# Ordered first loads, earlier Wo and w2 loads, LN2 by halves, and constant matmuls among the first row blocks

**Profile.** How to read it: one execution, slowest core, us unless ns; L and a number is a source line. 1 busy time by engine, 2 the same in 40 slices (tenths; PEclk the granted TensorE clock), 3 DMA queues, 4 the chain that set the end, 5 groups by cost and what they waited for, 6 DMA issues and landing times.

```text
span 1848.7 us, 25806 instructions; the slowest of 8 cores (1838.0 to 1848.7 us)
## 1 busy us (share of the span) xinstructions
PE 1756.0 (95%) x8588; PEld 822.8 (45%) x8756; DVE 808.9 (44%) x1233; ACT 412.3 (22%) x596; POOL 436.3 (24%) x468
## 2 busy tenths in 40 slices
PE   3889999999999999969999999999999998999999
PEld 2444444444444444424444444444444443444444
DVE  3653554444444457757732222222222258581001
ACT  2443333333333333412221111111111110000000
POOL 0003444444344445600012222222222211000000
PEclk9999999999999999979999999999999999999999
DMA  9532113111311133383254344374343419469321
GB/s 220 169 93 49 24 24 69 24 26 33 73 30 24 24 69 69 80 196 136 92 104 79 69 84 76 69 135 88 71 87 72 71 21 166 107 139 167 93 86 46
DMA packets 27487, 155.01 MB, mean 84 GB/s; under 512 B 3296, under 2 KB 3552, under 8 KB 12768
## 3 DMA queue, kind: packets, MB, share of 16 engines
q0 software_dynamic: 12672, 102.80, 31.5%
q1 hardware_dynamic: 14688, 50.56, 8.0%
HBM read 239.36 MB, written 16.78 MB: 139 GB/s over the span
## 4 chain that ended last, share of the span: by engine, by line
PE 87%; DMA 6%; DVE 2%; issue 2%; ACT 2%; DVEq 1%; POOL 0%; SPq 0%; ACTq 0%; POOLq 0%
PE PS L712 32%; PE PS L521 17%; PE PS L745 15%; PE PS L510 10%; PE PS L668 5%; PE PS L637 3%; DMA xin<-xt 3%; DMA wo<-wo 2%; PE PS L606 1%; PE PS L608 1%; DMA w2s<-w 1%; ACT xhat L786 1%; PE PS L572 0%; PE PS L653 0%; PE PS L561 0%
## 5 line engine op out<-in xcount | busy, mean ns | idle before, releaser
L712 PE MATMUL PS<-xqfm,slab 128*128 128x512 bf16 x2759 | 605.4, 379 | 3.0
L712 PEld LDWEIGHTS PS<-xqfm,slab 128*128 128x128 bf16 x2816 | 275.5, 98 | 331.9 <-issue 0.6
L521 PE MATMUL PS<-lnx,wqk 128*128 128x512 bf16 x1505 | 347.8, 379 | 1.4
L745 PE MATMUL PS<-w2s,arena 128*128 128x512 bf16 x1380 | 305.6, 381 | 8.8 <-DMA w2s<-w 7.1
L1043 DVE TENSOR_TENSOR ut<-PS,rt 128x512 f32<-128x512 f32 x88 | 60.9, 692 | 409.9 <-PE PS L712 409.9
L510 PE MATMUL PS<-wv_sb,lnx 128*128 128x512 bf16 x998 | 231.7, 381 | 2.0 <-DMA wv_sb<-wv 0.6
L521 PEld LDWEIGHTS PS<-lnx,wqk 128*128 128x128 bf16 x1536 | 149.3, 98 | 170.8
L463 POOL TENSOR_TENSOR sqacc<-sqacc,sq 128x512 f32<-128x512 f32 x86 | 108.4, 1260 | 464.8 <-ACT sq L829 464.8
L745 PEld LDWEIGHTS PS<-w2s,arena 128*128 128x128 bf16 x1408 | 138.3, 98 | 175.9 <-issue 12.3
L404 POOL TENSOR_TENSOR csum<-csum,eb 128x512 f32<-128x512 f32 (+3 forms) x112 | 126.3, 1128 | 273.1 <-ACT eb L807 271.5
L807 ACT ACTIVATE eb<-PS 128x1024 bf16<-128x1024 f32 x192 | 154.9, 808 | 93.5 <-DVE PS L958 72.4
(11 more groups left out here) (114 smaller groups left out, 1177.4 us busy)
## 6 DMA issues: line engine op xcount, KB each, us to landing
slab<-w POOLq DMA_DIRECT2D x44, 1024.0 KB, 8.4
w2s<-w POOLq DMA_DIRECT2D x16, 1408.0 KB, 20.6
wqk<-wqk POOLq DMA_DIRECT2D x16, 1024.0 KB, 8.3
xin<-xt SPq DMA_DIRECT2D x15, 1024.0 KB, 10.1
wo<-wo POOLq DMA_DIRECT2D x4, 2048.0 KB, 16.8
x1s<-xt SPq DMA_DIRECT2D x8, 1024.0 KB, 5.2
x1sp<-x1s SPq DMA_DIRECT2D x8, 1024.0 KB, 4.3
ot<-x1sp SPq DMA_DIRECT2D x32, 256.0 KB, 5.3
```

What stands on the lines that cost most here:

```text
L521: ins = t.matmul(bank(pb), wqk[a % 2][:, w0 + c * 128:w0 + c * 128 + 128], lnx[:, c * T + b * 512:c * T + b * 512 + 512], start=(c == 0), ...
L712: ins = t.matmul(bank(b0 + x), slab[fb % 4][:, x * D + c * 128:x * D + c * 128 + 128], xqfm[:, c * TQ + hf * 512:c * TQ + hf * 512 + 512], ...
L745: ins = t.matmul(bank(b), arena[:, f * TQ + hf * 512 + j * 128:f * TQ + hf * 512 + j * 128 + 128], w2s[slot][:, (f % 11) * 512:(f % 11) * ...
```

**Old kernel.**

| | before |
|---|---|
| time, median of 3 runs | 1853.29 us (1849.89 to 1855.72) |
| time of the profiled execution | 1850.28 us |
| its span, slowest core (core 6) | 1848.7 us; the other cores 1838.0 to 1848.6 |
| TensorE matmuls busy | 1756.0 us (95%) |
| VectorE, ScalarE, GpSimd busy | 808.9, 412.3, 436.3 us |
| mean granted TensorE clock, by core | 0.989 to 0.993 |
| chain that ended last | TensorE 87%, DMA 6%, VectorE 2%, ScalarE 2%, issue 2% |

**Task.**

```python
def attn(x, Wq, Wk, Wv, Wo):        # B, T, D = 4, 2048, 2048
    q, k, v = heads(x @ Wq), heads(x @ Wk), heads(x @ Wv)
    scores = einsum('bthd,bshd->bhts', q, k) * tril(ones(T, T))
    a = softmax(scores / T ** 0.5, axis=-1)
    return einsum('bhts,bshd->bthd', a, v).reshape(B, T, D) @ Wo

def quant(x):
    s = 127.0 / clip(max(abs(x), axis=-1), 1e-5, None)
    return clip(round(x * s), -128, 127) / s

def ffn(x, w13, w2, norm_w):
    x1, x3 = split(einsum('bsd,fd->bsf', quant(x), w13), 2, axis=-1)
    gated = square(relu(x1)) * x3
    return einsum('bsh,dh->bsd', quant(rmsnorm(gated, norm_w, 1e-5)), w2)

x = x + attn(layernorm(x), Wq, Wk, Wv, Wo)
x = x + ffn(layernorm(x), w13, w2, norm_w)
```

**Patch.**

- Block 0 of the rows is loaded by two queues, SyncE's and ScalarE's; all later blocks are loaded by GpSimd's queue, in one order with Wv and the first Q/K weights, into eight buffers instead of three. Small tiles move to other places for that. A K or Q tile of head 0 no longer has its own wait for the evictions.
- 88 matmuls on constants (`keep_running`) write to a bank that nobody reads: 40 ahead of the first transposes, 18 behind them, 18 within the first V projection, 12 ahead of the transposes of block 2.
- The list of filling tiles and their share per step change: four units now stand in the last step of a head. `head_out(h, 0)` moves to the next head's first step.
- wo2 and wo3 are loaded behind step 2 of the last head, and x1s tiles 0 to 2 at other points.
- The order of the first eight Wo tiles changes. LN2's normalised row is made in two halves; scaling moves from ScalarE to VectorE and is joined with the rounding; transposes follow two row tiles behind. `xqfm` is laid out by halves.
- The load of w2 piece (0, 0, 1) starts at the end of the first half's last w13 tile; the residual loads of the last stage wait for `v_q`.

```diff
 MAIN = []
 for _h in range(H):
-    m = []
+    m = [("K", _h, 1)]
     if _h % 4 == 0:
         m.append(("S", _h // 4, 0))
-    m += [("K", _h, 1), ("K", _h, 3)]
+    m.append(("K", _h, 3))
...
-WO = [(0, 0), (0, 1), (1, 0), (1, 1), (0, 2), (0, 3), (1, 2), (1, 3)]
+WO = [(0, 0), (0, 1), (1, 0), (1, 1), (0, 2), (1, 2), (0, 3), (1, 3)]
 WO += [(_t, _e) for _t in range(2, NQB) for _e in range(4)]
 WO_DONE = [1 + max(n for n in range(len(WO)) if WO[n][0] == _t) for _t in range(NQB)]

+WO_SCALE = [7, 9] + WO_DONE[2:]
...
-        upto = [k * total // FILL for k in range(FILL + 1)]
+        upto = [k * (total - 4) // FILL for k in range(FILL + 1)] + [total]
     else:
         own = 2 * UNITS["K"]
-        upto = [k * own // 3 for k in range(3)] + [own + k * (total - own) // 8 for k in range(9)]
-    return [upto[k + 1] - upto[k] for k in range(FILL)] + [0]
+        upto = [k * own // 3 for k in range(3)] + [own + k * (total - own) // 8 for k in range(9)] + [total]
+    return [upto[k + 1] - upto[k] for k in range(NS)]
...
-    xin = [place(f"xin{i}", (68 + 8 * i) * KIB, D, F32) for i in range(3)]
+    xin = [place(f"xin{i}", o * KIB, D, F32)
+           for i, o in enumerate((68, 76, 84, 132, 140, 178, 186, 194))]
...
-    x1s = [place(f"x1s{i}", (148 + 8 * i) * KIB, D, F32) for i in range(3)]
+    x1s = [place(f"x1s{i}", o * KIB, D, F32) for i, o in enumerate((148, 164, 156))]
...
-        for e in range(4):
-            sy.dma_start(xin[0][:, e * 512:e * 512 + 512], xt_d[0:128, e * 512:e * 512 + 512]
-                         ).then_inc(d_x0[e], 16)
-        for b in range(1, NB):
-            if b >= 3:
-                sy.wait_ge(a_xh, b - 2)
-            if b == 4:
-                sy.dma_start(identf[:], id_d[:]).then_inc(d_const, 16)
-                sy.dma_start(masks[:], mask_d[:]).then_inc(d_const, 16)
-                sy.dma_start(nw[:], nw_d[:]).then_inc(d_const, 16)
-            sy.dma_start(xin[b % 3][:], xt_d[b * 128:(b + 1) * 128, :]).then_inc(d_x[b % 3], 16)
-
-        sy.wait_ge(p_pj, last_index("K", H - 1) + 1)
-        for tc in range(2):
-            sy.dma_start(x1s[tc][:], xt_d[tc * 128:(tc + 1) * 128, :]).then_inc(d_xr[tc], 16)
-        sy.wait_ge(p_s, H * NS)
+        sy.dma_start(xin[0][:, 0:1024], xt_d[0:128, 0:1024]).then_inc(d_x0[0], 16)
+        sy.wait_ge(a_xh, 8)
+        sy.dma_start(identf[:], id_d[:]).then_inc(d_const, 16)
+        sy.dma_start(masks[:], mask_d[:]).then_inc(d_const, 16)
+        sy.dma_start(nw[:], nw_d[:]).then_inc(d_const, 16)
+
+        sy.wait_ge(p_pj, last_index("K", H - 2) + 1)
+        sy.dma_start(x1s[0][:], xt_d[0:128, :]).then_inc(d_xr[0], 16)
+        sy.wait_ge(p_s, (H - 1) * NS)
+        sy.wait_ge(g_sum, 2 * acc_count((H - 1) * NS + 1, 0))
+        sy.dma_start(x1s[1][:], xt_d[128:256, :]).then_inc(d_xr[1], 16)
+        sy.wait_ge(d_wo[3], 16)
         sy.dma_start(x1s[2][:], xt_d[256:384, :]).then_inc(d_xr[2], 16)
         for tc in range(NQB):
             sy.wait_ge(v_wo, WO_DONE[tc])
             sy.dma_start(x1sp_d[tc * 128:(tc + 1) * 128, :], x1s[tc % 3][:]).then_inc(d_sp[tc % 3], 16)
             if tc + 3 < NQB:
-                sy.wait_ge(a_y, tc + 1)
+                sy.wait_ge(a_y, 2 * tc + 2)
                 sy.wait_ge(d_sp[tc % 3], 16 * (tc // 3 + 1))
                 sy.dma_start(x1s[tc % 3][:], xt_d[(tc + 3) * 128:(tc + 4) * 128, :]
                              ).then_inc(d_xr[tc % 3], 16)

         for i in range(3):
             sy.wait_ge(d_sp[i], 16 * len(range(i, NQB, 3)))
-        sy.wait_ge(p_f, 2 * NT)
+        sy.wait_ge(v_q, 24)
         for p in range(NPASS):
             for i in range(8):
                 e, tc = out_tile(8 * p + i)
...

     @blk.gpsimd
     def gpsimd_program(g):
-        g.dma_start(identb[:], id_d[:]).then_inc(d_constb, 16)
-        for q in range(4):
+        def load_x(b):
+            if b >= 8:
+                g.wait_ge(a_xh, b - 7)
+            g.dma_start(xin[b % 8][:], xt_d[b * 128:(b + 1) * 128, :]).then_inc(d_x[b % 8], 16)
+
+        def load_wv0(q):
             g.dma_start(wv[:, q * 2048:(q + 1) * 2048],
                         wv_d[0][:, q * 2048:(q + 1) * 2048]).then_inc(d_wv0[q], 16)
+
+
+        g.dma_start(identb[:], id_d[:]).then_inc(d_constb, 16)
+        load_x(1)
+        for q in range(3):
+            load_wv0(q)
+        load_x(2)
+        load_wv0(3)
+        load_x(3)
+        load_x(4)
         g.dma_start(wqk[0][:], wqk_d[0]).then_inc(d_wqk[0], 16)
-        g.wait_ge(p_pj, 8)
+        for b in range(5, NB):
+            load_x(b)
         g.dma_start(wqk[1][:], wqk_d[1]).then_inc(d_wqk[1], 16)
         g.wait_ge(p_pj, last_index("V", 0) + 1)
         g.dma_start(wv[:], wv_d[1]).then_inc(d_wv, 16)
...
                 g.dma_start(wo[0][:], wo_d[0]).then_inc(d_wo[0], 16)
             for k in range(4):
                 column_sums(h, k)
+                if h == H - 1 and k == 2:
+                    g.wait_ge(p_pj, last_index("K", h) + 1)
+                    g.dma_start(wo[2][:], wo_d[2]).then_inc(d_wo[2], 16)
+                    g.dma_start(wo[3][:], wo_d[3]).then_inc(d_wo[3], 16)
             if h >= 1:
                 g.wait_ge(p_z, 2 * h - 1)
             g.wait_ge(g_sum, 2 * acc_count(h * NS + NS, 0))
...
             g.wait_ge(p_pj, last_index("K", h) + 1)
             if h + 2 < H:
                 g.dma_start(wqk[h % 2][:], wqk_d[h + 2]).then_inc(d_wqk[h % 2], 16)
-            elif h == H - 1:
-                g.dma_start(wo[2][:], wo_d[2]).then_inc(d_wo[2], 16)
-                g.dma_start(wo[3][:], wo_d[3]).then_inc(d_wo[3], 16)
             for k in range(5, NS):
                 column_sums(h, k)
         g.wait_ge(p_z, 2 * H)
...
                     g.dma_start(slab[nxt % 4][:], w13_d[nxt]).then_inc(d_w13[nxt % 4], 16)
             if t in (40, 44):
                 el = (t - 40) // 4
-                g.wait_ge(v_xq, 2 * NQB)
                 for i in range(3):
                     g.wait_ge(d_sp[i], 16 * len(range(i, NQB, 3)))
                 load_w2(0, el, 0)
+            if t == LAST_OF_HALF[0]:
+                g.wait_ge(p_f, 2 * t + 2)
+                load_w2(0, 0, 1)

         g.wait_ge(p_f, 2 * NT)
-        load_w2(0, 0, 1)
         load_w2(0, 1, 1)
         load_w2(0, 1, 2)
         g.wait_ge(p_st, 2)
...
                 else:
                     t.wait_ge(v_ev, 2 * b + 2)
                 for c in range(DC):
+                    if (a, b, c) == (0, 0, 12):
+                        keep_running(18)
                     if a == 0 and c % 4 == 0:
                         t.wait_ge(d_wv0[c // 4], 16)
                     ins = t.matmul(bank(pb), lnx[:, c * T + b * 128:c * T + b * 128 + 128],
...
             t.matmul(bank(4 + half), onesb[:], zhi[half][:], start=True, stop=False)
             t.matmul(bank(4 + half), onesb[:], zlo[half][:], start=False, stop=True).then_inc(p_z, 1)

+        def keep_running(count):
+
+            for _ in range(count):
+                t.matmul(bank(3), onesb[:], cntb[:, 0:512], start=True, stop=True)
+
         def transposes1(b):
+            if b == 0:
+                t.wait_ge(d_constb, 16)
             t.wait_ge(a_xh, b + 1)
             if b >= 2:
                 t.wait_ge(v_ev, 2 * b - 2)
...
                                       xhat[b % 2][:, c * 128:c * 128 + 128], identb[:])
                 ins.then_inc(p_t, 1)

-        t.wait_ge(d_constb, 16)
         t.wait_ge(v_const, 1)
+        keep_running(40)
         transposes1(0)
+        keep_running(18)
         n = 0
         for b in range(NB):
+            if b == 1:
+                keep_running(12)
             if b + 1 < NB:
                 transposes1(b + 1)
             for _ in PRE[b]:
...
                                    stop=(last and x == 1))
                 ins.then_inc(p_pv, 1)

-        def transposes2(tc):
-            t.wait_ge(v_xqr, tc + 1)
+        def transposes2(tc, halves=(0, 1)):
             if tc >= 2:
                 t.wait_ge(v_xq, 2 * tc - 2)
             else:
                 t.wait_ge(v_z, 2 * H)
-            for half in range(2):
+            for half in halves:
+                t.wait_ge(v_xqr, 2 * tc + half + 1)
                 bo = (4 + 2 * (tc % 2) + half) * 1024
                 for i in range(8):
                     c = half * 8 + i
...
         output(3, 0, DC - 1)
         for n, (tc, e) in enumerate(WO):
             output(n, DC - 1 if n < 4 else 0, DC)
-            if 1 <= tc < NQB - 1 and n + 1 == WO_DONE[tc]:
-                transposes2(tc - 1)
+            if tc >= 2 and n + 1 == WO_DONE[tc]:
+                transposes2(tc - 2)

         def stats_transposes(hf, b0):
             t.wait_ge(v_mx, LAST_OF_HALF[hf] + 1)
...
             for x in range(2):
                 for c in range(DC):
                     ins = t.matmul(bank(b0 + x), slab[fb % 4][:, x * D + c * 128:x * D + c * 128 + 128],
-                                   xqfm[:, c * TQ + hf * 512:c * TQ + hf * 512 + 512],
```

(90 more changed lines are left out.)

**Effect.** Run time went down by 3.2%.

| | before | after |
|---|---|---|
| time | 1854.24 us (1849.89 to 1855.72, 4 executions) | 1793.26 and 1793.52 us |
| ratio after / before, 95% interval | | 0.9676 (0.9647 to 0.9704) |
| spans of the cores | 1838.0 to 1848.7 us | 1790.3 to 1791.5 us |
| mean granted clock, by core | 0.989 to 0.993 | 0.999 to 1.000 |

Two of four executions after the change had one die at a mean granted clock of 0.89 to 0.94 and took 1975.4 and 1919.6 us; they are left out of the comparison.

The account below looks back on a forecast made before the run. The prediction took TensorE, busy for 95% of the span, to bound the kernel, so only pauses and half-clock stretches could be won. Its terms, 14 - 1 + 12 + 2 + 4 = 31 us, gave 1822 us, between 1809 and 1838.

Parts of the forecast that it names:

- the first row blocks: First stage: ordered loads and eight buffers cut TensorE's pauses, clock stays up, 14 us gained; constant matmuls cost 1.
- Wo and LN2: Wo and LN2 stage: sooner Wo loads and a row scale two row tiles behind gain 12 of at most 18 us.
- w2: Start of the w2 stage: of TensorE's 7.1 us wait only 2 us are gained, as core 1 waits for VectorE instead.
- the heads: Last step of each head: four filling matmuls gain 4 us of TensorE's 11.7 us wait for exponentials.
- The limit of 18 us: Wo and LN2 stage: the most that the change could gain there, 18 us.
- the discount for VectorE's extra pass over each row: Wo and LN2 stage: 12 us expected of at most 18, because VectorE gets one more pass over each row.
- The strongest way to the other side: Row loads: GpSimd's one queue moves about 205 GB/s instead of 249, TensorE starves, about 1862 us; chance of slower 0.03.

**Why the prediction was wrong.**

It forecast 1822 us, between 1809 and 1838, 31 us less than before, from four terms: 13 us from the first row blocks, 12 from Wo and LN2, 2 from w2 and 4 from the heads. Measured were 1793.4 us, 61 us less. The direction was right and one term of four was sized rightly. The main cause of the outcome is that nearly all pauses of TensorE behind the first stage went away, and with them most stretches at half clock (1.2 GHz): behind the row blocks the listed pauses fell from 40.2 us on the slowest core before to 6.0 us on the slowest core after. Between the same events of these two cores the heads took 17.4 us less (654.2 to 636.8), Wo and LN2 18.5 us less (131.8 to 113.3), the w2 stage 9.2 us less (320.9 to 311.7) and the row blocks 13.2 us less (130.4 to 117.2).

- **The row blocks: 13 forecast, 13.2 measured, partly by luck.** The prediction held that ordered loads would cut TensorE's pauses from 39 to 42 us down to 26, that a clock that stays up would give 2 us more, and that the matmuls on constants would cost 1; it wrote 14 and not 15 to 18 for the first two. The main part held: without the 88 constant matmuls, on the same core, the pauses were 28.6 us against 40.0 before. The two small terms came to nothing: without the constants the granted clock fell to 0.70 between 30 and 40 us, and yet the stage ended at 117.1 us on average, against 117.2 with them (1794.05 us in all, against 1793.4). Data set the pace there, so a faster TensorE only waited. The 13.2 us are also those of the core that had been slowest in this stage; the average of the eight cores is 9.3 us. The fear that one queue of GpSimd would move the rows too slowly, 205 GB/s and 1862 us in all, did not come true: the DMA engines moved 227 GB/s between 30 and 40 us and 335 GB/s between 40 and 50 us. The Trainium skill, "DMA: Bandwidth & Descriptors", section "Issuing engines are not separate DMA queues", says that DMAs run on the same 16 DMA engines whichever engine issued them; the trace is in line with it, as loads issued nearly all by GpSimd kept these engines busy for 0.98 to 1.03 of every window of 10 us between 20 and 80 us.

- **The heads: wrong by 13 us, the largest miss.** The prediction took 4 us for the share of the 11.7 us wait for exponentials that four filling matmuls in a head's last step would remove, and gave no price to the waits for VectorE's sums (4.2 us in 3 pauses). The failed step is pricing a wait by a fraction of its idle time. With the filling share alone put back, the kernel took 1803.21 us, 9.8 more, and 7.1 us of waiting for exponentials in 15 pauses returned. With the output of the first half alone put back into its own head's last step it took 1798.99 us, 5.6 more, and 4.2 us of waiting for VectorE's sums returned. With all three edits of the heads undone it took 1811.64 us, 18.2 more. The 22 pauses of the kernel before, 15.9 us, became 3 of 2.5 us, and each had cost more than its idle time: 0.16 us for the matmul that would have overlapped the next. That makes 13.4 + 3.1 = 16.5 of the 17.4 us. A lower clock was no part of it on the slowest core of the kernel before, where it was 1.00 in every 20 us of the heads.

- **w2: wrong by 7 us, a misread releaser.** The prediction held that the 7.1 us wait for the w2 load was mostly not to be won, because another core, core 1, stood 5.3 us on VectorE's rounded rows at that place, as if a second limit lay close behind. There was none. With only that load put back to its late place, the kernel took 1801.60 us, 8.2 more, and every core paused again; seven cores named the load, among them core 1 (3.3 us, all for the load). On core 3, which named only VectorE, VectorE rounded its rows at the same pace as in the changed kernel, where TensorE waited for none of them. In the kernel before four of the eight cores had named VectorE, for 4.2 to 7.8 us, where the others named the load for 4.0 to 8.4 us. What tells the two apart in a timeline is which row TensorE needs next, and when VectorE had finished it.

- **Wo and LN2: mis-sized, 12 forecast, 18.5 measured.** The limit of 18 us was about right; the discount for VectorE's extra pass over each row was wrong. The waits of 8.6 us for wo and 6.0 us for the rounded rows `xq` are gone, and the mean clock of the stage rose from 0.92 to 0.98. VectorE is indeed busier there, 96.0 of 113.3 us against 87.1 of 131.8, but TensorE no longer waits for `xq` at all. With only the loads of wo2 and wo3 started 5.5 us later, the kernel took 3.5 to 5.6 us more, and one core stood 3.5 us for them, at clock 0.50 afterwards. That the 6.0 us wait ended through LN2 by halves and its lag of two row tiles is read from the traces alone, and the rest of the wait for wo may have gone with the tile order or with the moved residual loads; no run shows these by themselves.

- **The strongest way to the other side** (one queue starves TensorE, 1862 us) did not occur.

**What to carry to other kernels.**

When one engine is busy for 95% of the span, list its pauses and ask of each whether the edit takes away its last releaser. If it does and no second one stands behind it, price it in full, with the overlap that is lost at every pause and, behind a pause of several us, the slower clock. Before a second releaser on another core is taken for a second limit, check in the timeline which piece of data the waiting instruction needs and when that was finished. Filling pauses with useless matmuls kept the clock up here and gained nothing, because a load set the pace. The same holds for a low clock ahead of a wait: it costs only what it adds beyond that wait.

**What the runs showed of the hardware.**

- After the same short pauses the clock fell on some cores and not on others. With the edits of the heads undone, core 7 had two pauses of 0.47 and 0.43 us and 56 matmuls of 8 columns between 650 and 654.2 us. The next six matmuls took 2.72 us, and the granted clock was 0.75 between 655 and 660 us (1.2 GHz for about half of that time). Core 0 ran the same instructions with pauses of 0.46 and 0.65 us; there the six took 1.46 us and the clock stayed at 1.00. It fell at that place on cores 2, 6 and 7 of the eight, and what decides it no run shows. In the changed kernel, core 1, TensorE had no pause from 640 to 660 us and the clock was 1.00. Core 7, then core 0, with the heads as before:

```profile
651.05 0.27 PE L663 MATMUL PS<-eb,vt 128*128 128x128 bf16 x2 [0.47 <-ACT eb L836]
...
651.50 1.15 PE L549 MATMUL PS<-ind,vt 128*128 128x8 bf16 x40
653.09 0.59 PE L663 MATMUL PS<-eb,vt 128*128 128x512 bf16 x2 [0.43 <-ACT eb L836]
...
654.14 2.72 PE L537 MATMUL PS<-lnx,wqk 128*128 128x512 bf16 x6
657.39 0.41 PE L577 MATMUL PS<-zhi,onesb 128*128 128x512 bf16 x1 [0.52 <-DVE pvu L961]
```

```profile
650.05 0.27 PE L663 MATMUL PS<-eb,vt 128*128 128x128 bf16 x2 [0.46 <-ACT eb L836]
...
652.30 0.38 PE L663 MATMUL PS<-eb,vt 128*128 128x512 bf16 x1 [0.65 <-ACT eb L836]
...
653.14 1.46 PE L537 MATMUL PS<-lnx,wqk 128*128 128x512 bf16 x6
656.38 0.38 PE L577 MATMUL PS<-zhi,onesb 128*128 128x512 bf16 x1 [1.79 <-DVE pvu L961]
```

- The cores came together. Before, their spans spread over 10.7 us (1838.0 to 1848.7), after over 1.2 us. The spread had stood in the three stages with waits for loads: 7.1 us in the row blocks, 2.9 in Wo and LN2, 4.9 in w2, against 1.8 in the heads and 0.1 in w13. With the one w2 piece late the spans spread over 5.2 us again, with the Wo loads late over 7.9 us (1789.3 to 1797.2).
